# Counting the edges of a graph layer in 80 groups of 500 edges, with two narrow target ranges a group

### Which function is being tuned?

```python
h = jnp.maximum(_layernorm(x, axis=-1), 0.0)
def sage_conv(h, W_l, b_l, W_r):
    aggr = jax.ops.segment_sum(h[src], dst, num_segments=n) * inv_deg
    return aggr @ W_l + b_l + h @ W_r
# per expert, two layers: h = relu(sage_conv(h, Wl[e, l], bl[e, l], Wr[e, l]))
sel = jnp.take_along_axis(expert_outputs, top_i[:, :, None], axis=1)
x = x + jnp.sum(sel * top_v[:, :, None], axis=1)
```

### What was edited?

A group has 4 columns of 125 edges, so there are 80 groups. Each half of a group (two columns) has its own range of 24 targets with its own lowest target, so `hotA` has 240 columns. The two halves are counted into two 240-column areas of one PSUM bank, and VectorE adds each to `C` with an addition of its own, which waits for the addition before it. ScalarE writes three of the four columns of `hotB`, VectorE the fourth, as before the fifth. The minimum, maximum and the conditions of the flag are computed for each half.

```diff
-ACT_B = 4
+ACT_B = 3
+NEAR = 24
-    CH = 5
+    CH = 4
+    HALVES = 2
-    assert G * EG == NE and G == 64 and G % SLOTS == 0
+    assert G * EG == NE and G == 80 and G % SLOTS == 0
...
-            V.tensor_reduce(minmax[:, 0:1], dst_f, AX.X, ALU.min)
-            link(V.tensor_reduce(minmax[:, 1:2], dst_f, AX.X, ALU.max))
+            dst_h = dst_f.rearrange("g (h e) -> g h e", h=HALVES)
+            V.tensor_reduce(minmax[:, 0:HALVES], dst_h, AX.X, ALU.min)
+            link(V.tensor_reduce(minmax[:, HALVES:2 * HALVES], dst_h, AX.X, ALU.max))
...
-            def one_hots(u, gi, cols, first_b=ACT_B):
+            def one_hots(u, gi, cols, first_b, width):
                 for c in range(CH):
-                    ins = V.tensor_scalar(hotA[:, u, c, :], iota16[0:EP, :], cols[:, c, gi], None,
+                    ins = V.tensor_scalar(hotA[:, u, c, 0:width], iota16[0:EP, 0:width], cols[:, c, gi], None,
                                           ALU.is_equal)
...
             def add_counts(g):
+                bases = [dve.value_load(base_i[0:1, h, g:g + 1], min_val=0, max_val=N - 1) for h in range(HALVES)]
                 dve.wait_ge(S["counted"], g + 1)
-                if g:
-                    dve.wait_ge(S["added"], g)
-                b = dve.value_load(base_i[0:1, g:g + 1], min_val=0, max_val=N - 1)
-                dest = C3[:, :, bass.ds(b, WIN)]
-                V.tensor_tensor(dest, ring[g % SLOTS][:, 0:AW].rearrange("p (t n) -> p t n", n=WIN), dest, ALU.add
-                                ).then_inc(S["added"], 1)
+                for h, b in enumerate(bases):
+                    if g or h:
+                        dve.wait_ge(S["added"], HALVES * g + h)
+                    dest = C3[:, :, bass.ds(b, NEAR)]
+                    V.tensor_tensor(dest, ring[g % SLOTS][:, h * AN:(h + 1) * AN].rearrange(
+                        "p (t n) -> p t n", n=NEAR), dest, ALU.add).then_inc(S["added"], 1)
...
+            def count_near(u):
+                per = CH // HALVES
+                for c in range(CH):
+                    h = c // per
+                    mm = T.matmul(ring[u][:, h * AN:(h + 1) * AN], hotB[:, u, c, :], hotA[:, u, c, 0:AN],
+                                  start=(c % per == 0), stop=(c % per == per - 1))
+                return mm
...
-                        pe.wait_ge(S["added"], g - SLOTS + 1)
-                    count(g % SLOTS, True, True).then_inc(S["counted"], 1)
+                        pe.wait_ge(S["added"], HALVES * (g - SLOTS + 1))
+                    count_near(g % SLOTS).then_inc(S["counted"], 1)
```

More of the change, by code:

```diff
@@ L42, in sage_moe_kernel @@
     G = NE // EG
-    assert G * EG == NE and G == 64 and G % SLOTS == 0
+    assert G * EG == NE and G == 80 and G % SLOTS == 0
     AW = NT * WIN
-    assert AW <= 512
+    AN = NT * NEAR
+    assert AW <= 512 and HALVES * AN <= 512
     NWIN = (N + WIN - 1) // WIN
@@ L89, in sage_moe_kernel @@
         Wr16 = at("Wr16", 65280, [P, 2, 2, FC, D], F16)
+        row = at("row", 73472, [P, 2 * HALVES, G], F32)
         W1 = at("W1", 81920, [P, E, 2, 2, FC, D], F16)
@@ L154, in sage_moe_kernel @@
         ones32 = sb("ones32", [P, 1], F32)
-        minmax = early("minmax", [G, 2], F32)
-        row = early("row", [P, 2, G], F32)
-        base_i = sb("base_i", [1, G], I32)
+        minmax = early("minmax", [G, 2 * HALVES], F32)
+        ones_row = early("ones_row", [1, P], F32)
+        base_i = sb("base_i", [1, HALVES, G], I32)
         chk3 = early("chk3", [1, 8], F32)
@@ L193, in sage_moe_kernel @@
         iota_i = zt.ap().rearrange("p a d -> p (a d)")[:, 0:AW].bitcast(I32)
-        chk = at("chk", 131072, [1, 3, G], F32)
+        chk = at("chk", 131072, [1, 3 * HALVES, G], F32)
         w32_flat = W32.ap().rearrange("p a b -> p (a b)")
@@ L206, in sage_moe_kernel @@
         slo_i = zt.ap().rearrange("p a d -> p (a d)")[0:G, 512:512 + EG]
-        mm_bc = w32_flat[0:G, 6 * EG:6 * EG + 2 * EP].rearrange("p (k e) -> p k e", k=2)
+        mm_bc = w32_flat[0:G, 6 * EG:6 * EG + 2 * HALVES * EP].rearrange("p (k e) -> p k e", k=2 * HALVES)
         absB = zt.ap()[0:EP, 1, 0:ACT_B * P].bitcast(F16).rearrange("p (s c b) -> p s c b", s=2, c=ACT_B)
@@ L843, in _ @@
             dve.wait_ge(S["edges_cast"], 1)
-            V.tensor_reduce(minmax[:, 0:1], dst_f, AX.X, ALU.min)
-            link(V.tensor_reduce(minmax[:, 1:2], dst_f, AX.X, ALU.max))
-            V.tensor_scalar(mm_bc[:, 0, :], mm_bc[:, 0, :], minmax[:, 0:1], None, ALU.add)
-            V.tensor_scalar(mm_bc[:, 1, :], mm_bc[:, 1, :], minmax[:, 1:2], None, ALU.add
-                            ).then_inc(S["edges_split"], 1)
+            dst_h = dst_f.rearrange("g (h e) -> g h e", h=HALVES)
+            V.tensor_reduce(minmax[:, 0:HALVES], dst_h, AX.X, ALU.min)
@@ L850, in _ @@
+            link(V.tensor_reduce(minmax[:, HALVES:2 * HALVES], dst_h, AX.X, ALU.max))
+            for k in range(2 * HALVES):
+                ins = V.tensor_scalar(mm_bc[:, k, :], mm_bc[:, k, :], minmax[:, k:k + 1], None, ALU.add)
+            ins.then_inc(S["edges_split"], 1)
             dve.wait_ge(S["edges_T"], 1)
-            V.tensor_copy(row[0:EP, 0, :], ring[3][0:EP, 0:G])
-            link(V.tensor_copy(row[0:EP, 1, :], ring[3][0:EP, G:2 * G]))
-            V.tensor_copy(base_i[:], row[0:1, 0, :])
+            link(V.tensor_copy(row[0:EP].rearrange("p k g -> p (k g)"), ring[3][0:EP, 0:2 * HALVES * G]))
@@ L854, in _ @@
+            V.tensor_copy(base_i[:], row[0:1, 0:HALVES, :])
             dve.wait_ge(S["edge_cols"], 2)
-            link(V.scalar_tensor_tensor(out=col_c[:], in0=shi_c[:], scalar=float(WIN), in1=dst_c[:],
+            link(V.memset(chk[:], -1.0))
+            link(V.scalar_tensor_tensor(out=col_c[:], in0=shi_c[:], scalar=float(NEAR), in1=dst_c[:],
                                         op0=ALU.mult, op1=ALU.add))
-            V.tensor_tensor(col_c[:], col_c[:], row[0:EP, 0:1, :].to_broadcast([EP, CH, G]), ALU.subtract)
@@ L859, in _ @@
[L859 to L865, removed]
@@ L866, in _ @@
-            V.tensor_scalar(chk3[:, 3:4], chk3[:, 0:1], float(WIN), None, ALU.is_ge)
+            per = CH // HALVES
+            for h in range(HALVES):
+                V.tensor_tensor(col_c[:, h * per:(h + 1) * per, :], col_c[:, h * per:(h + 1) * per, :],
+                                row[0:EP, h:h + 1, :].to_broadcast([EP, per, G]), ALU.subtract)
+            FAR = 4
+            mn, mx = row[0:1, 0:HALVES, :], row[0:1, HALVES:2 * HALVES, :]
+            V.tensor_tensor(chk[:, 0:2, :], mx, mn, ALU.subtract)
@@ new lines, in _ @@
+            V.tensor_tensor(chk[:, 2, :], mx[:, 0, :], mn[:, 1, :], ALU.subtract)
+            V.tensor_tensor(chk[:, 3, 0:G - 1], mx[:, 1, 0:G - 1], mn[:, 0, 1:G], ALU.subtract)
+            link(V.tensor_tensor(chk[:, 4:6, 0:G - FAR], mx[:, :, 0:G - FAR], mn[:, :, FAR:G], ALU.subtract))
+            V.tensor_reduce(chk3[:, 0:1], chk[:, 0:2, :].rearrange("p k g -> p (k g)"), AX.X, ALU.max)
+            V.tensor_reduce(chk3[:, 1:2], chk[:, 2:4, :].rearrange("p k g -> p (k g)"), AX.X, ALU.max)
+            link(V.tensor_reduce(chk3[:, 2:3], chk[:, 4:6, :].rearrange("p k g -> p (k g)"), AX.X, ALU.max))
@@ L867, in _ @@
+            V.tensor_scalar(chk3[:, 3:4], chk3[:, 0:1], float(NEAR), None, ALU.is_ge)
             V.tensor_scalar(chk3[:, 4:5], chk3[:, 1:2], 0.0, None, ALU.is_gt)
@@ L1023, in add_counts @@
             def add_counts(g):
+                bases = [dve.value_load(base_i[0:1, h, g:g + 1], min_val=0, max_val=N - 1) for h in range(HALVES)]
                 dve.wait_ge(S["counted"], g + 1)
-                if g:
-                    dve.wait_ge(S["added"], g)
-                b = dve.value_load(base_i[0:1, g:g + 1], min_val=0, max_val=N - 1)
-                dest = C3[:, :, bass.ds(b, WIN)]
-                V.tensor_tensor(dest, ring[g % SLOTS][:, 0:AW].rearrange("p (t n) -> p t n", n=WIN), dest, ALU.add
-                                ).then_inc(S["added"], 1)
+                for h, b in enumerate(bases):
[4 more added lines that the diff above has]
+                        "p (t n) -> p t n", n=NEAR), dest, ALU.add).then_inc(S["added"], 1)
             def hots(g):
-                one_hots(g % SLOTS, slice(g, g + 1), col_c).then_inc(S["hot_ready"], 1)
+                one_hots(g % SLOTS, slice(g, g + 1), col_c, ACT_B, AN).then_inc(S["hot_ready"], 1)
             links_before = chain[0]
@@ L1050, in _ @@
                     add_counts(g)
-                dve.wait_ge(S["added"], G)
+                dve.wait_ge(S["added"], HALVES * G)
             chain[0] = links_before
@@ L1059, in _ @@
                     with dve.Fori(0, G) as g:
-                        one_hots(0, bass.ds(g, 1), col_c, 0).then_inc(S["slow_hot"], 1)
+                        one_hots(0, bass.ds(g, 1), col_c, 0, AW).then_inc(S["slow_hot"], 1)
                         dve.wait_ge(S["slow_counted"], w * G + g + 1)
@@ L1281, in _ @@
```

(11 more changed lines are left out.)

### What does the profiler show before the change?

How to read it: one execution, slowest core, us unless ns; L and a number is a source line. 1 busy time by engine, 2 the same in 40 slices (tenths; PEclk the granted TensorE clock), 3 DMA queues, 4 the chain that set the end, 5 groups by cost and what they waited for, 6 DMA issues and landing times.

```text
span 701.2 us, 10800 instructions
## 1 busy us (share of the span) xinstructions
PE 620.8 (89%) x3391; PEld 309.7 (44%) x3391; DVE 431.1 (61%) x947; ACT 310.6 (44%) x604; POOL 198.8 (28%) x191
## 2 busy tenths in 40 slices
PE   2378999999999999799698798979899999999991
PEld 2223444444444456444243344544445455454540
DVE  6998999989975757749977672523433333233330
ACT  3779997998985242443242331222412222222220
POOL 5010100101000168245732242224343334424311
PEclk9999999999999989899989999999999999999996
DMA  8314451411512991376178374444333434443310
GB/s 233 117 57 146 159 189 60 181 57 52 186 73 68 314 294 58 56 227 239 54 218 172 136 287 125 74 119 143 107 116 100 143 95 143 122 133 117 99 59 17
DMA packets 45172, 93.73 MB, mean 134 GB/s; under 512 B 12367, under 2 KB 12879, under 8 KB 45041
## 3 DMA queue, kind: packets, MB, share of 16 engines
q1 hardware_dynamic: 31664, 47.96, 21.4%
q0 software_dynamic: 13440, 44.87, 21.0%
HBM read 64.74 MB, written 32.45 MB: 139 GB/s over the span
## 4 chain that ended last, share of the span: by engine, by line
PE 69%; DVE 13%; issue 7%; DMA 5%; ACT 3%; SPq 1%; DVEq 0%; POOL 0%; ACTq 0%; POOLq 0%
PE ring L1568 12%; PE ring L1315 9%; PE ps_z L1335 9%; PE ps_a L1530 8%; PE ps_a L1522 6%; PE ring L1494 6%; PE ps_a L1335 5%; PE ring L1433 3%; PE ps_a L1494 2%; DMA wrow<-wm_dram 2%; DMA out_dram<-tb,tab 2%; PE ring L1473 1%; DVE inv_bc L1081 1%; PE ps_z L1506 1%; DMA prev<-out_dram,tab 1%
## 5 line engine op out<-in xcount | busy, mean ns | idle before, releaser
L1568 PE MATMUL ring<-h,csel 128*128 (+1 forms) x396 | 89.1, 379 | 0.0
L1016 DVE TENSOR_SCALAR hotA<-iota,col_c 125x480 f16<-125x480 f16 x320 | 87.1, 338 | 0.0
L668 ACT ACTIVATE zt<-iota,nslo_c 125x128 f16<-125x128 f16 x256 | 80.9, 388 | 0.5 <-issue 0.5
L1315 PE MATMUL ring<-hotA,hotB 125*128 125x480 f16 x320 | 75.4, 365 | 5.7 <-DVE hotB L1019 3.9
L1335 PE MATMUL ps_z<-Wr,hT 128*128 128x512 f16 (+1 forms) x312 | 74.6, 379 | 0.0
L1530 PE MATMUL ps_a<-W,agT 128*128 x276 | 65.1, 387 | 7.3 <-DVE agT L1260 4.8
L1253 DVE SCALAR_TENSOR_TENSOR ahl<-ring,tab,ahl 128x512 f16<-128x512 f32 x23 | 17.3, 751 | 87.9 <-ACT ahl L786 87.9
L1522 PE MATMUL ps_a<-W,hsel 128*128 x276 | 63.4, 379 | 0.9 <-DVE hsel L1230 0.9
L1494 PE MATMUL ring<-W0ab,aT 128*128 128x512 f16 (+1 forms) x264 | 59.7, 386 | 4.2 <-DVE h L1194 4.2
L1568 PEld LDWEIGHTS ring<-h,csel 128*128 128x128 f16 (+1 forms) x396 | 38.8, 98 | 45.8
L772 ACT ACTIVATE tb<-tb,tab 128x512 f32<-128x512 f32 x23 | 16.6, 722 | 94.4 <-DVE tb L1238 94.4
(11 more groups left out here) (254 smaller groups left out, 975.5 us busy)
## 6 DMA issues: line engine op xcount, KB each, us to landing
W<-in_L_gnn_Wl_dram POOLq DMA_DIRECT2D x10, 1024.0 KB, 7.0
R_dram<-Rout SPq DMA_DIRECT2D x36, 256.0 KB
H_dram<-h SPq DMA_DIRECT2D x36, 256.0 KB
W<-in_L_gnn_Wr_dram POOLq DMA_DIRECT2D x6, 1024.0 KB, 9.3
b1r<-in_L_gnn_bl_dram SPq DMA_DIRECT2D x23, 256.0 KB, 3.7
h<-R_dram SPq DMA_DIRECT2D x4, 1024.0 KB
h<-R_dram SPq DMA_DIRECT2D x3, 1280.0 KB, 8.3
CT_dram<-cts SPq DMA_DIRECT2D x9, 320.0 KB, 3.6
```

What stands on the lines that cost most here:

```text
L668: nc.scalar.activation(absB[:, g % 2, c, :], iota16[0:EP, 0:P], ACT.Abs, bias=nslo_c[:, c, g:g + 1]).then_inc(S["absB_ready"], 1)
L1016: ins = V.tensor_scalar(hotA[:, u, c, :], iota16[0:EP, :], cols[:, c, gi], None, ALU.is_equal)
L1315: mm = T.matmul(ring[u][:, 0:AW], hotB[:, u, c, :], hotA[:, u, c, :], start=(start and c == 0), stop=(stop and c == CH - 1))
L1568: mm = T.matmul(ring[0][:], columns_of(i)[0:ROWS[s], s, :], hrow(s, b), start=False, stop=(s == NT - 1 and b == 1))
```

### How long did it take before?

| | |
|---|---|
| median of three runs | 702.93 us (702.76 to 703.96) |
| profiled execution, its own time | 702.96 us |
| its span in the profile | 701.2 us |
| TensorE busy | 620.8 us (89%) |
| VectorE busy | 431.1 us (61%) |
| ScalarE busy | 310.6 us (44%) |
| counting stage | from 51 to 227 us |
| ScalarE's two passes for `hotB` (L668, L671) | 80.9 and 46.2 us |

### What happened to the run time?

The edit cost 5.2% of the run time.

The changed kernel takes 739.9 us (737.95 to 742.81) against 702.85 us for the kernel before: a ratio of 1.0519, with a 95% interval of 1.0477 to 1.0561. It is slower by 37 us.

The account below looks back on a forecast made before the run. TensorE's chain was taken to bound the counting stage at 169 us; the floor falls to about 160 us, less about 6 us given back and 0.7 us for preparation, so about 3 us are gained: 700 us, 690 to 711.

Parts of the forecast that it names:

- What bounded the stage before: Counting stage: the chain of waits runs on TensorE, 1.01 us a count and 1.30 a half root product, 169 us.
- The sizes on the engines: Counting stage after: VectorE's target one-hots 69 us, source one-hots 20, 160 additions 63; ScalarE's passes near 125.
- the 32 us for 80 groups: TensorE's counting matmuls, if their time halves with their columns; with 104 us more, TensorE needs 136 us.
- The floor of about 160 us for the engines: Counting stage after: VectorE about 159 us with 19 us of overlap, ScalarE near 160, down from 169.
- I give back about 6 us: Counting stage: allowance for an addition waiting for the one before it and for two loaded registers.
- The sum itself: Whole kernel: floor from 169 to about 160 us, about 6 and 0.7 us given back, about 3 us gained.
- The strongest case on the other side: VectorE's wait between a group's additions and register loads not hidden: 0.2 us a group, 16 in all, 709 us; slower 0.36.
- The preparation: Ahead of the counting stage: a longer preparation, costing 0.7 us.

### Why was the prediction wrong?

The forecast was a small gain, 700 us with a range from 690 to 711; measured were 739.9 us. The main cause: the change made VectorE's instruction queue the limit of the counting stage. A group's two register loads of 0.63 us each, and a second address step behind the wait for the group's first addition, take longer than the engine's work between the additions. With one load and one address step, and every instruction on the engines kept, the stage took 159.4 us in place of 205.5, and the kernel was 1.5% faster than before instead of 5.2% slower (ratio 0.9847, 0.9798 to 0.9896, against 1.0519, 1.0477 to 1.0561).

- **What bounded the stage before: right.** TensorE led, at 1.01 us a count and 1.30 us a half root product; it was busy for 168.5 us of the 175.7.
- **The sizes on the engines: right.** The prediction had the target one-hots at 69 us, the source one-hots at 20, the 160 additions at 63, and ScalarE's two passes near 125. The trace has 67.8, 20.2, 65.4 and 126.9 us (77.7 + 49.2). Four counting matmuls of 240 columns take 0.41 us in the chain, which makes the 32 us for 80 groups that stood in the sum.
- **The floor of about 160 us for the engines: too high, and met by luck.** With one load and one address step the stage took 159.4 us, and with no load at all again 159.4 us, but both kept the wait between a group's additions, which the floor did not hold. With no loads and no such wait, and every instruction on the engines kept, the stage took 152.5 us, with VectorE busy for 149.4 of them.
- **The step that failed: "I give back about 6 us" for the wait between a group's additions and its two register loads.** The changed kernel's stage was 46 us longer (205.5 - 159.4) than the one with one load and one address step, and 53 us longer (205.5 - 152.5) than the one with no loads and without that wait. Of the 46 us, 0.50 x 80 = 40 us are what the median group lost (2.19 us in place of 1.69); the other 6 us lie outside the median group and were not told apart. The forecast added up busy time, and the queue's work is not in busy time. (The sum itself, 169 - 160 - 6 - 0.7, leaves 2 us of gain, where the forecast took 3.)
- **The strongest case on the other side named the right place, at less than half its price.** Register loads and the wait that are not hidden were to cost 0.2 us a group, for 709 us in all; measured were 0.50 us a group.
- **How the two parts add up.** After a group's second addition has started, the engine needs 1.25 us until it can begin the next group's first one. One load fits: with two address steps the queue needs 0.20 until the load starts, 0.63 for it and 0.17 from it to the addition, 1.00 us in all. Two loads need 1.63 us and stand out by 0.38: with two address steps, the second load took the median group from 1.80 to 2.19 us. With one address step the loads begin 0.02 us after the second addition has started, not 0.20, so two of them need 1.45 us and stand out by 0.20: from 1.69 to 1.90 us. The second address step also moves the second addition from 0.44 to 0.55 us after the first.

Why the address step matters so much is, in part, a question of where a wait is spent. With the wait on the addition itself (one address step a group), the next load starts 0.02 us after that addition has started; with the wait on the address step, 0.20 us, in the median. The Trainium skill, Perfetto Trace Analysis, section "DVE / Act Engine Instruction (TENSOR_ADD, Activation, etc)", says that an instruction for the engine is pushed into a wait queue together with its wait, while the sequencer reads on; an instruction of the sequencer alone, by the section "Sequencer-only Instruction (DRAIN, etc)", waits in the sequencer itself. These traces agree in the order of the two, 0.02 and 0.20 us, but not in the reading on: in no group of either kernel did the next load start while the addition still waited.

Two rivals were ruled out as the main cause. The engine work of 160 additions and 80 groups stayed in full in the kernel with one load and one address step, whose stage took 159.4 us. Making 80 groups alone, with one range of 48 targets and one addition, cost about 8 us (708.47 against 700.71 us). The wait between the two additions by itself was worth 7 us of the stage (159.4 to 152.5 us, with fixed addresses). In the changed kernel the wait also holds the second address step; both loads and both address steps without the wait were not run, so what the wait costs there is not told apart from the address step.

The preparation was 1.4 us longer, not 0.7. Behind the stage the profiled execution lost another 8.6 us. In 2.3 us of it the eight gate matmuls right behind the stage took 5.28 in place of 2.96 us: TensorE had done nothing from 254 to 260 us, and the granted clock was 0.50, the lower of its two levels (1.2 GHz), from 260 to 264 us, where the kernel before had 1.00. Where the other 6.3 us went was not settled: the stretch behind the stage lasted 471 to 479 us in the experiments, 474.1 before and 482.7 in the changed kernel.

### What carries over to other kernels?

Count a queue's work beside its engine's: a register load with its register work and check took 0.63 us here, an address step 0.10 us until its addition started, and neither shows in busy time. One such load in the shadow of 1.25 us of engine work was free; the second cost 3.5% of the kernel with one address step and 5.2% with two. Where work is cut into smaller pieces with dynamic addresses, the time of the queue for one piece has to stay below the time of the engine for it. One address step ahead of the wait was cheaper than a second one behind it (1.5 to 3.2% of the kernel); two different addresses both worked out ahead of the wait were not run.

### What did the runs show of the hardware that was not expected?

- A wait between two additions of VectorE that do not overlap costs time by itself: with fixed addresses the second started 0.434 us after the first with the wait and 0.318 us without. The Trainium skill, VectorE: DVE Perf Modes, section "The DRAIN you can't avoid", reports that for a row of copies the semaphore "costs nothing extra here"; for these additions of 240 columns from PSUM the measurement differs, and the kernel without these waits was 1.2% faster still (ratio to the kernel before 0.9746 for 0.9860).
- As TensorE waited more (45.0 us for the one-hots, 3.9 before), its granted clock was no longer full throughout the stage: 0.91 from 60 to 80 us, 0.88 from 120 to 140 us and 0.83 from 160 to 180 us, where the kernel before had 1.00 in each. It set the stage's length in places only: in the chain from 52 to 262 us TensorE's root products and counting matmuls have 8%, VectorE's additions 28.8% and the register loads 18.3%.
